# A cross-attention kernel whose first loads, roundings and projections are put in another order, with unread matmuls in TensorE's waits

### What does this kernel compute?

```python
def _L0_xattn_ref(x, context, Wq, Wk, Wv, Wo, bo):   # x is layer-normed first
    q = (x @ Wq).reshape(B, Nq, h, dh)
    k = (context @ Wk).reshape(B, Nk, h, dh)
    v = (context @ Wv).reshape(B, Nk, h, dh)
    scores = jnp.einsum('bqhd,bkhd->bhqk', q, k) * scale
    attn = jax.nn.softmax(scores, axis=-1)
    out = jnp.einsum('bhqk,bkhd->bqhd', attn, v).reshape(B, Nq, h * dh)
    return out @ Wo + bo
...
x = x + _L0_xattn_ref(_layernorm(x, axis=-1), ctx_768, ...)
x = x + _L0_attn_ref(_layernorm(x, axis=-1), ...)     # scan over 64 tokens, 64 states
x = x + _L0_ffn_ref(_layernorm(x, axis=-1), ...)      # 6-bit blocks of 32
```

### What does the change do?

Four things change. The loads: group 1's weights are followed by two quarters of the context's rows, then the query weights of groups 2 and 3, the other rows, and the key weights of groups 2 and 3; small vectors come ahead of the output weights. The roundings: both high parts of the context columns go to ScalarE, both low parts to VectorE, in the order of the chunks, with group 0's queries rounded after chunk 0; GpSimd does none of them. The projections: only group 0 is projected before the loop; group 1 follows in steps 1 and 2, the query half of groups 2 and 3 in step 5, their key half in steps 6 and 8, in other banks than before. The weighted sum of tile 0 waits for one group instead of four. And `filler(n)` writes a matmul of 128 n columns into bank 3, whose result nobody reads: 4 of 512 columns as warm-up instead of 11 of 128, and 2, 2 and 3 blocks of 128 in three later waits. Two weight stages (`WO_STEPS`, `FWQ_STEPS`) start some steps later.

```diff
-WARM_UP = 11
+WARM_UP = 4
...
-LATE_QK = {4 + k: EARLY_Q + 1 + k for k in range(QGROUPS - EARLY_Q - 1)}
-WO_STEPS, OP_STEP = (6, 10), 14
-FWQ_STEPS = [step for step in range(7, 4 * TILES) if step % 4 != 2]
+LATE_Q, LATE_QK = 5, {6: 2, 8: 3}
+WO_STEPS, OP_STEP = (8, 10), 14
+FWQ_STEPS = [step for step in range(9, 4 * TILES) if step % 4 != 2 or step > 12]
...
-    Q_BANK, QP_BANK = [bank[4], bank[5], bank[4]], [bank[6 + j % 2] for j in range(QGROUPS)]
+    Q_BANK, QP_BANK = [bank[4], bank[5], misc], [o_bank, misc, misc, misc]
...
@@ sync: the loads
-            for j in range(EARLY_Q, QGROUPS):
-                load_q(j)
-            for g in range(NG):
+            load_q(1)
+            for g in range(2):
                 load_rows(g)
+            for j in range(2, QGROUPS):
+                sp_.dma_start(wq[:, j], wq_d[j]).then_inc(s_wq[j], 16)
+            for g in range(2, NG):
+                load_rows(g)
+            for j in range(2, QGROUPS):
+                sp_.dma_start(wk[:, j], wk_d[j]).then_inc(s_wk[j], 16)
+            sp_.dma_start(xb[:], x_d).then_inc(s_xb, 16)
...
@@ gpsimd
-            for c, (c0, n) in enumerate(CHUNKS):
-                pool.wait_ge(s_ctTh, c + 1)
-                low = ctT[DT:P, c0:c0 + n]
-                pool.tensor_tensor(low, ctB[DT:P, c0:c0 + n], low.bitcast(F32), ALU.subtract).then_inc(s_ctT, 1)
...
@@ scalar
-            def columns_tail(c):
+            def columns_high(c):
                 c0, n = CHUNKS[c]
                 act.wait_ge(s_ct[c], 32)
+                act.activation(ctH[:, c0:c0 + n], ctA[:, c0:c0 + n], ACT.Copy).then_inc(s_ctH, 1)
                 act.activation(ctT[:, c0:c0 + n], ctB[:, c0:c0 + n], ACT.Copy).then_inc(s_ctTh, 1)
...
             place_q(0)
-            for c in range(NG):
-                columns_tail(c)
-            for j in range(EARLY_Q):
-                qprime_high(j)
-            place_q(1)
+            columns_high(0)
+            qprime_high(0)
+            for c in range(1, NG):
+                columns_high(c)
...
-                    if t == 0 and c == 0:
-                        qprime_high(EARLY_Q)
-                    if t == 0 and 1 <= c <= 2:
-                        rows_high(c - 1)
-                    if t == 0 and c == NG - 1:
+                    if t == 0 and c == 1:
+                        place_q(1)
+                    if t == 0 and c == 2:
+                        qprime_high(1)
+                    if t == 1:
+                        rows_high(c)
+                    if step == LATE_Q:
                         place_q(2)
-                    if t == 1 and c <= 1:
-                        rows_high(c + 2)
...
@@ vector
-            def columns(c):
+            def columns_low(c):
                 c0, n = CHUNKS[c]
-                dve.wait_ge(s_ct[c], 32)
-                dve.tensor_copy(ctH[:, c0:c0 + n], ctA[:, c0:c0 + n]).then_inc(s_ctH, 1)
                 dve.wait_ge(s_ctH, c + 1)
                 dve.tensor_tensor(ctL[:, c0:c0 + n], ctA[:, c0:c0 + n], ctH[:, c0:c0 + n].bitcast(F32),
                                   ALU.subtract).then_inc(s_ctL, 1)
+                dve.wait_ge(s_ctTh, c + 1)
+                low = ctT[DT:P, c0:c0 + n]
+                dve.tensor_tensor(low, ctB[DT:P, c0:c0 + n], low.bitcast(F32), ALU.subtract).then_inc(s_ctT, 1)
...
             place_q(0)
-            for c in range(NG // 2):
-                columns(c)
-            for j in range(EARLY_Q):
-                qprime_low(j)
-            place_q(1)
-            for c in range(NG // 2, NG):
-                columns(c)
+            columns_low(0)
+            qprime_low(0)
+            for c in range(1, NG):
+                columns_low(c)
...
+                    if t == 0 and c == 1:
+                        place_q(1)
                     if t == 0 and c == NG - 1:
-                        qprime_low(EARLY_Q)
+                        qprime_low(1)
+                    if step == LATE_Q:
                         place_q(2)
...
@@ tensor
+            def filler(n):
+                pe.matmul(bank[3][:, 0:n * P], ident[:], ident[:].unsqueeze(1).broadcast_to([P, n, P]), start=True, stop=True)
+
             for _ in range(WARM_UP):
-                pe.matmul(misc[:, 0:P], ident[:], ident[:], start=True, stop=True)
+                filler(4)

             pe.wait_ge(s_x0, 1)
             for k in range(2):
                 last = pe.transpose(bank[5][:, NQ * k:NQ * k + NQ], x0[:, P * k:P * k + P], ident[0:NQ, 0:NQ])
             last.then_inc(s_x0T, 1)
+            filler(2)
             pe.wait_ge(s_xT0, 1)
...
                 if t == 0 and g == 0:
-                    pe.wait_ge(s_qpL, QGROUPS * len(RUNS))
+                    pe.wait_ge(s_qpL, EARLY_Q * len(RUNS))
...
             project_q(0)
-            for j in range(EARLY_Q):
-                project_qk(j)
-            project_q(1)
+            filler(2)
+            project_qk(0)
+            filler(3)
...
                     if t == 0 and c == 1:
-                        project_qk(EARLY_Q)
-                    if t == 0 and c == NG - 1:
+                        project_q(1)
+                    if t == 0 and c == 2:
+                        project_qk(1)
+                    if step == LATE_Q:
                         project_q(2)
                     if step in LATE_QK:
                         project_qk(LATE_QK[step])
```

More of the change, by code:

```diff
@@ L496, in _ @@
                 load_columns(c)
-            for j in range(EARLY_Q, QGROUPS):
-                load_q(j)
-            for g in range(NG):
+            load_q(1)
+            for g in range(2):
                 load_rows(g)
+            for j in range(2, QGROUPS):
[5 more added lines that the diff above has]
+            sp_.dma_start(xb[:], x_d).then_inc(s_xb, 16)
+            for dst, src in ((bo_r[:], bo_d.partition_broadcast(NQ)), (cols[:], cols_d),
+                             (bias_r[:], fb_d.partition_broadcast(NQ))):
+                sp_.dma_start(dst, src).then_inc(s_vec, 16)
             sp_.dma_start(wo[:], wo_d).then_inc(s_wo, 16)
@@ L505, in _ @@
                 sp_.dma_start(dst, src).then_inc(s_small, 16)
[L506 to L509, removed]
             sp_.dma_start(fw[:], fw_d.rearrange("p h d -> p (h d)")).then_inc(s_fw, 16)
@@ L550, in _ @@
             pool.memset(qd, 0.0).then_inc(s_cleared, 1)
-            for c, (c0, n) in enumerate(CHUNKS):
-                pool.wait_ge(s_ctTh, c + 1)
-                low = ctT[DT:P, c0:c0 + n]
-                pool.tensor_tensor(low, ctB[DT:P, c0:c0 + n], low.bitcast(F32), ALU.subtract).then_inc(s_ctT, 1)
-            pool.wait_ge(s_ctT, NG)
             for g, (k0, n) in enumerate(GROUPS):
@@ L590, in tail @@
                         pool.wait_ge(s_ctL, NG)
+                    if p == 1:
                         pool.wait_ge(s_fwq, QUANT_OPS)
@@ L938, in fw_step @@
                     dve.wait_ge(s_fw, 16)
-                    dve.wait_ge(s_qp, QGROUPS)
                     dve.wait_ge(s_cleared, 1)
@@ L1148, in project_q @@
                 b, (j0, j1) = Q_BANK[batch], Q_BATCHES[batch]
+                if batch == 2:
+                    pe.wait_ge(s_qpL, 2 * len(RUNS))
                 for j in range(j0, j1):
@@ L1161, in project_qk @@
                 need = min(j1 for _, j1 in Q_BATCHES if j < j1)
-                wait(pe, s_qpL, (j - 1) * len(RUNS))
+                if j >= 2:
+                    pe.wait_ge(s_qpL, j * len(RUNS))
                 pe.wait_ge(s_qdA, need)
@@ L1350, in _ @@
                         scores(t, c)
-                    if t == 1 and c == 0:
-                        pe.wait_ge(s_qdA, QGROUPS)
-                        pe.wait_ge(s_qdD, QGROUPS)
                     if 1 <= t < TILES:
@@ L1398, in _ @@
                         pe.wait_ge(s_xbc, 1)
+                        pe.wait_ge(s_qpL, QGROUPS * len(RUNS))
                         wait(pe, s_misc, misc_turn("xb", 0))
```

### What did one profiled run look like?

The page is one execution under the profiler, slowest core; times in us unless marked ns, Lnnn a source line. Parts: engine busy times, 40 slices in busy tenths (PEclk is TensorE's granted clock), DMA queues, the critical chain, the costliest instruction groups (busy, mean ns, idle before and its releaser), DMA issues.

```text
span 178.5 us, 3271 instructions; the slowest of 8 cores (177.2 to 178.5 us)
## 1 busy us (share of the span) xinstructions
PE 145.1 (81%) x917; PEld 128.9 (72%) x917; DVE 121.7 (68%) x227; ACT 75.1 (42%) x205; POOL 71.9 (40%) x79
## 2 busy tenths in 40 slices
PE   5827999899999999999999929983889905892623
PEld 5727988889889998999989829973788804651411
DVE  1184466686985484865627999799347899999541
ACT  3142168757657435453374616810015883000010
POOL 4073064301602000011279999088703992590000
PEclk9965699999999999999999985898556995558555
DMA  4899999100000000000059000000007800000000
GB/s 81 232 273 327 308 291 202 46 0 4 0 0 4 0 4 4 0 0 4 6 104 370 0 0 4 0 0 4 0 4 136 338 0 2 0 0 0 0 0 15
DMA packets 6990, 12.31 MB, mean 69 GB/s; under 512 B 1117, under 2 KB 4094, under 8 KB 6846
## 3 DMA queue, kind: packets, MB, share of 16 engines
q1 hardware_dynamic: 6974, 12.12, 23.9%
HBM read 12.01 MB, written 0.10 MB: 68 GB/s over the span
## 4 chain that ended last, share of the span: by engine, by line
PE 57%; DVE 16%; issue 11%; DMA 8%; SPq 3%; ACT 2%; DVEq 1%; ACTq 0%
PE bank L1222 10%; DVE state L1011 9%; PE bank L1207 7%; PE bank L1224 5%; PE bank L1188 5%; DMA decay<-wq 4%; DMA ct<-bc_scratch 3%; PE bank L1272 3%; PE bank L1198 3%; PE bank L1191 3%; PE bank L1197 3%; PE bank L1194 3%; PE bank L1254 2%; PE bank L1257 2%; DVE state L1002 1%
## 5 line engine op out<-in xcount | busy, mean ns | idle before, releaser
L1222 PE MATMUL bank<-rows,ptH 128*128 128x386 f32 (+1 forms) x104 | 34.6, 387 | 4.6 <-DVE ptL L903 3.9
L892 DVE TENSOR_REDUCE cmax<-bank 128x1 f32<-128x384 f32 (+2 forms) x32 | 18.2, 568 | 17.8 <-PE bank L1198 17.5
L1011 DVE TENSOR_TENSOR_SCAN state<-decay,state 128x528 f32<-128x528 f32 x16 | 28.3, 1810 | 0.0
L1310 PE MATMUL bank<-decay,ident 128*128 128x256 f32 x56 | 21.4, 538 | 6.9 <-DVE decay L1016 6.0
L1224 PE MATMUL bank<-rows,ptL 128*128 128x194 f32 (+1 forms) x104 | 26.9, 259 | 0.0
L700 ACT ACTIVATE ptH<-bank 128x384 fp32r<-128x384 f32 (+1 forms) x32 | 16.5, 518 | 23.9 <-PE bank L1207 23.6
L1222 PEld LDWEIGHTS bank<-rows,ptH 128*128 128x128 f32 (+1 forms) x104 | 20.4, 196 | 5.0 <-issue 5.0
L903 DVE TENSOR_TENSOR ptL<-bank,ptH 128x384 fp32r<-128x384 f32 (+1 forms) x32 | 18.8, 589 | 5.8 <-ACT ptH L700 5.0
L1310 PEld LDWEIGHTS bank<-decay,ident 128*128 128x128 f32 x56 | 14.1, 270 | 11.2 <-issue 9.1
L1224 PEld LDWEIGHTS bank<-rows,ptL 128*128 128x128 f32 (+1 forms) x104 | 20.7, 199 | 0.0
L692 ACT ACTIVATE prob<-bank,nmax 128x384 f32<-128x384 f32 (+2 forms) x32 | 18.0, 591 | 4.8 <-DVE nmax L896 4.3
(11 more groups left out here) (218 smaller groups left out, 283.3 us busy)
## 6 DMA issues: line engine op xcount, KB each, us to landing
bcr<-bc_scratch SPq DMA_DIRECT2D x4, 512.0 KB, 7.8
ct<-bc_scratch SPq DMA_DIRECT2D x4, 512.0 KB, 7.9
decay<-wq SPq DMA_DIRECT2D x4, 256.0 KB, 7.5
decay<-wk SPq DMA_DIRECT2D x4, 256.0 KB, 7.6
wo_s<-wo SPq DMA_DIRECT2D x1, 1024.0 KB, 10.6
state<-ctxT SPq DMA_DIRECT2D x4, 192.0 KB, 6.2
bcr<-ctx SPq DMA_DIRECT2D x2, 288.0 KB, 9.6
state<-ctxT SPq DMA_DIRECT2D x2, 256.0 KB, 5.3
```

The lines of the kernel that those rows point to most:

```text
L892: ins = dve.tensor_reduce(cmax[:, t % 2, c:c + 1], bank[c][:, 0:n], AX.X, ALU.max)
L1011: dve.tensor_tensor_scan(out=flat, data0=dA[p][:, h, s, :].rearrange("p s q -> p (s q)"), data1=flat, initial=0.0, op0=ALU.mult, op1=ALU.a ...
L1222: pe.matmul(o_bank[:, 0:RW], ptH[i % PT_BUFS][0:m, k, :], rows[0:m, k0 + k, :], start=k0 + k == 0, stop=False)
L1310: last = pe.matmul(red_ps[p][h], ident[:], dA[p][:, h, s0:s0 + per, 1:], start=i == half[0] and s0 == s.start, stop=i == half[-1] and s0 + ...
```

### How long did it take before?

| what | value |
|---|---|
| time, median of 3 (lowest to highest) | 181.15 us (180.51 to 181.15) |
| time of the profiled execution | 180.0 us |
| its span, slowest core | 178.5 us (cores 177.2 to 178.5) |
| TensorE busy | 145.1 us, 81% |
| VectorE busy | 121.7 us, 68% |
| ScalarE busy | 75.1 us, 42% |
| GpSimd busy | 71.9 us, 40% |

### What did the forecast say?

The prediction took TensorE to be bound by waits ahead of the second tile's scores. Its terms, 2.6 - 1.7 + 1.3, gave about 2.2 us, perhaps more if the clock stays up; forecast 178.6 us, range 176.0 to 180.9.

### What happened to the run time?

The kernel needs nearly the same time, 0.43% more.

| | before | after |
|---|---|---|
| time, median of 20 runs (lowest to highest of the undisturbed ones) | 180.41 us (179.42 to 181.46) | 181.39 us (180.88 to 182.04) |
| ratio, after to before | | 1.0043, 95% interval 1.0028 to 1.0058 |
| span of the profiled execution, by core | 177.2 to 178.5 us | 178.0 to 180.0 us |
| TensorE busy | 145.1 us | 146.3 us |
| GpSimd busy | 71.9 us | 66.1 us |

What follows compares the result with a forecast made beforehand.

Steps and rivals of the forecast that it cites:

- That tile 1 would start about 2.6 us earlier: Ahead of the second tile's scores: tile 1's scores begin at an estimated 22.2 instead of 24.80, 2.6 us earlier.
- VectorE paced tile 0 as said: At the start: with the weight wait gone, VectorE sets the pace, with eight rounding remainders of 0.56 us each.
- The term of 1.1 us for the wide warm-up: Warm-up: 16 blocks instead of 11 end up to 2.3 us later, of which 1.1 was counted in the 22.2.
- the moved projection would cost up to 1.7 us: In tile 1: projecting the last two groups, formerly done while TensorE waited for the maximum, costs up to 1.7 us.
- the freed weighted sum give 1.3 back: Tile 1's weighted sum no longer waits for all four groups: estimated 1 to 1.5 us back, 1.3 in the sum.
- That the clock might stay up: TensorE's clock, half at the start before: if it stays up, the idle saved may be larger; no size given.
- That TensorE is nearly gapless afterwards: After the start: TensorE has almost no waits, so the gain of about 2.2 us carries to the end.
- The sum: Whole kernel: 2.6 - 1.7 + 1.3, given as about 2.2 us gained.
- idle time that might be saved: TensorE's idle time: the saving may be larger if the clock stays up; the prediction gave no size.
- The way named for a slower outcome: Low-pace warm-up and clock drops through tile 0: start gains nothing, moved projection adds 1.7, giving 182.9 us; slower, chance 0.08.

### Why was the prediction wrong?

The forecast was 178.6 us, 2.5 under the 181.15 then known; measured were 181.39 against 180.41, a ratio of 1.0043. The main cause is that the change took two pieces of work out of TensorE's waits in tile 0 and put them into tile 1, where TensorE has no time to spare: the query projection of the last two groups, which TensorE itself does, and the rounding of the context rows on ScalarE and GpSimd, for which it then waits. With the projection put back and the rounding one step earlier, and all else of the change kept, the kernel took 178.43 us, a ratio of 0.9894 to the kernel before.

- **That tile 1 would start about 2.6 us earlier: right.** The median over the cores went from 24.24 to 21.18, 3.06 earlier. The wait of 3.39 us for the second group's weights was gone, and VectorE paced tile 0 as said: TensorE's wait of 1.18 us there was for its placement of the second group, behind two of the maxima. The term of 1.1 us for the wide warm-up was of the right size: it took 5.18 to 6.30 us by core where the narrow one had taken 4.05 to 5.03, at the medians 0.7 more. But it cost nothing in the end: with the warm-up of before on the better schedule the kernel measured 0.9925 of the time before, against 0.9894 with the wide one, because TensorE then waited 0.2 to 1.6 us for query weights on seven of the eight cores.
- **That the moved projection would cost up to 1.7 us and the freed weighted sum give 1.3 back: this step failed.** The net of -0.4 was in truth -3.3 on every core: from tile 1 to tile 3 a core took 21.3 us before and 24.65 after, at full clock. The 1.7 was near: the projection ran from 25.36 to 27.10 on the slowest core. The 1.3 had no row behind it: the wait for all query groups was 0.72 us before, and one of 0.42 for the same groups came back in tile 2, ahead of a transpose that the change made wait for them. And the prediction had no term for the rows' rounding. Before, two of its four pieces ran in tile 0; the change put all four into tile 1, the last behind the tile's first exponential, and the weighted sum waited 0.64 for GpSimd's remainder. With the rounding alone one step earlier, 0.9 of the 3.3 came back.
- **The two pieces are worth more together than singly.** With only the projection moved back, 0.4 us of those 3.3 came back, since the weighted sum now waited 1.1 us for the rows; with only the rounding moved earlier, 0.9; with both, 2.4 to 2.7. Whoever undoes one part alone would find less than a third of the loss. About 0.7 us stays open between the 21.97 of both and the 21.3 of before. Waits of 0.5, 0.4 and 0.3 us remain in tile 2 in all these kernels, against the one of 0.72 that went, so they make up some 0.5 of it; the key projections of the last two groups, which the change put two and three steps later, are a likely source, but no run moved them back.
- **That the clock might stay up: half right.** Up to tile 1 the granted clock was 1.00 on every core. But four of the eight cores lost it in the new wait of 1.79 us ahead of tile 1 and ran at 0.50 from about 22 to 25.5 us: 26.2 us from tile 1 to tile 3 instead of 24.65. With unread matmuls in that wait no core lost it, and the kernel gained at most 0.4 us (181.0), since a core with a later start and full clock then ended last. The Trainium skill, page "TensorE: Matmul & The Clock Gate", section "What's actually happening", has the throttled state as the default that activity releases; the traces agree, with 0.50 behind the wait and 1.00 where it was filled, though four cores kept 1.00 behind the unfilled wait too.
- **That TensorE is nearly gapless afterwards: wrong for tiles 1 and 2, of no harm from tile 3 on.** Between the start of tile 1 and that of tile 3 TensorE had one wait of 0.7 us before; after, it had four of 0.3 to 0.6 us, 1.9 in all. From tile 3 to the end the kernels took 132.2 and 132.5 us, so what was lost by tile 3 is what the end shows.
- **The sum** as written, 2.6 - 1.7 + 1.3, is 2.2 and gives 178.9; the 178.6 has 0.3 more for idle time that might be saved, for which there is no term.
- **The way named for a slower outcome** put the loss into tile 0, where the start would gain nothing. The start gained its 3 us; only the moved projection of that sentence, and a clock that fell later than it said, were part of what happened.

### What carries over to other kernels?

Work that stands in a wait is free where it is, and is paid in full where the engine is busy: before counting the gain of an earlier start, list everything that the freed time used to cover, on the helper engines too, and where it goes. When two pieces are moved into the same stage, undo them together as well as singly, since the one can cover the wait that the other causes. And on eight cores the slowest decides: compare the starts of stages core by core, because a saving on one kind of core may only hand the end to another.

### What did the runs show of the hardware that had not been expected?

- The same wait did not do the same to every core. After the change, cores 1 and 3 both stood 1.79 us ahead of tile 1; core 1 kept a granted clock of 1.00 from 22 to 25 us, core 3 showed 0.51, 0.50 and 0.50 in the same three microseconds. What went with the fall was the time at which the wait ended. In the three kernels that kept this wait unfilled (the change, the change with the rounding earlier, the change without its three fillers), the seven cores that lost their clock in it began tile 1 at 20.92 to 21.21 us, and the seventeen that kept it at 21.24 or later. So the cores that came to tile 1 first were the ones that lost it; why is not shown.
- The recorded clock of the first microseconds does not tell the pace. The windows of the kernel before show 1.00 from the first matmul on, but its 22 warm-up instructions of 128 columns took 5.03 us, 0.229 each, where eight of that size took 1.13 us in tile 1, 0.141 each, at the same 1.00. The eight wide instructions of after took 5.18 to 6.30 us by core within one execution.
